# Scale factors of the second normalization in five parts in place of three

### What is the reference?

```python
edge_index = jnp.stack([src, dst])
x = x + _L0_gnn_ref(_layernorm(x, axis=-1), edge_index, L0_gnn_W, L0_gnn_a_left, L0_gnn_a_right)
x = x + _L0_ffn_ref(_layernorm(x, axis=-1)[None], ...)[0]
# inside _L0_ffn_ref
h = (x_flat @ W_gat).reshape(M, HEADS, NUM_EXPERTS)     # 256 -> 16 columns a node, gathered by edge
a_src = (h * att_src).sum(-1)
a_dst = (h * att_dst).sum(-1)
```

### What does the change do?

The list of parts has five entries of ten tiles in place of 20, 20 and 10. The computation of scale factors runs after every second chunk on VectorE, and ScalarE waits for it after every tenth tile. The other lines follow the count of the two semaphores, by two more each.

```diff
-LN_PARTS = [0, 20, 40, 50]
+LN_PARTS = [0, 10, 20, 30, 40, 50]
...
             merge_runs(FFN)
-            rstd(4, 0, TILES)
-            act.wait_ge(variance, 6)
+            rstd(6, 0, TILES)
+            act.wait_ge(variance, 8)
...
-            dve.wait_ge(act_answer, 5)
+            dve.wait_ge(act_answer, 7)
...
-            dve.wait_ge(act_answer, 6)
+            dve.wait_ge(act_answer, 8)
```

### What does the profiler show before the change?

The page is one execution under the profiler, slowest core; times in us unless marked ns, Lnnn a source line. Parts: engine busy times, 40 slices in busy tenths (PEclk is TensorE's granted clock), DMA queues, the critical chain, the costliest instruction groups (busy, mean ns, idle before and its releaser), DMA issues.

```text
span 3421.9 us, 57102 instructions
## 1 busy us (share of the span) xinstructions
PE 2362.1 (69%) x10441; PEld 1616.6 (47%) x10441; DVE 1976.8 (58%) x5031; ACT 1177.7 (34%) x3626; POOL 2011.5 (59%) x2064
## 2 busy tenths in 40 slices
PE   2752377777777777771546888888888889888820
PEld 1431244444444444441435666666666666666520
DVE  8687466666666666666913444444444444444459
ACT  1431133333333333330323444444444444444410
POOL 1000577777777777750037777777777777777500
PEclk9565588888888889885557999999999999999955
DMA  7102444444444444433342222222222222222259
GB/s 199 36 22 48 122 136 132 131 134 132 133 136 133 134 131 133 131 99 78 90 78 43 55 58 54 53 53 54 53 58 57 55 53 53 53 53 54 46 118 267
DMA packets 251424, 312.79 MB, mean 91 GB/s; under 512 B 105388, under 2 KB 196912, under 8 KB 251178
## 3 DMA queue, kind: packets, MB, share of 16 engines
q1 hardware_dynamic: 171402, 177.20, 19.1%
q0 software_dynamic: 79808, 133.69, 18.0%
HBM read 255.31 MB, written 54.14 MB: 90 GB/s over the span
## 4 chain that ended last, share of the span: by engine, by line
POOL 32%; PE 25%; issue 14%; DVE 12%; DMA 3%; ACT 2%; ACTq 1%; DVEq 1%; SPq 1%; POOLq 0%
POOL LOOP L665 32%; PE BANK L1010 16%; PE BANK L970 5%; DVE X L1623 2%; PE BANK L980 1%; DVE FW L1400 1%; DVE RM L1402 1%; PE BANK L935 1%; PE BANK L1029 1%; DVE LOOP L1543 1%; DVE XLR L1396 1%; ACTq L765 1%; ACT XS L804 1%; DVE LOOP L1373 1%; DMA LOOP<-g_table,IDXB 1%
## 5 line engine op out<-in xcount | busy, mean ns | idle before, releaser
L665 POOL DMA_INDIRECT LOOP<-f_table,IDXB x1136 | 1122.0, 988 | 351.2 <-issue 344.1
L665 POOL DMA_INDIRECT LOOP<-g_table,IDXB x880 | 847.9, 964 | 300.2 <-issue 265.6
L1010 PE MATMUL BANK<-LOOP 128*128 128x96 f32 (+1 forms) x4032 | 946.3, 367 | 70.2 <-DVE LOOP L1386 48.3
L1010 PEld LDWEIGHTS BANK<-LOOP 128*128 128x128 f32 x4032 | 665.0, 207 | 277.4 <-issue 144.2
L1396 DVE SCALAR_TENSOR_TENSOR XLR<-XS 32x256 f32<-32x256 f32 (+1 forms) x126 | 52.7, 418 | 743.2 <-ACT XS L804 743.2
L774 ACT ACTIVATE LOOP<-BANK 32x24 f32<-32x24 f32 (+1 forms) x1008 | 268.6, 272 | 543.5 <-PE BANK L1010 531.6
L1019 PE MATMUL BANK<-BODY,LOOP 128*128 (+1 forms) x1088 | 397.5, 486 | 0.0
L766 ACT ACTIVATE LOOP<-ERS 125x12 bf16 (+1 forms) x1008 | 218.2, 217 | 407.8 <-issue 383.2
L1386 DVE TENSOR_TENSOR LOOP<-LOOP,BANK 125x24 f32 x568 | 100.8, 177 | 407.4 <-ACT LOOP L774 340.3
L1373 DVE TENSOR_TENSOR LOOP<-LOOP,BANK 128x512 f32<-128x512 f32 x440 | 297.4, 676 | 0.2 <-ACT LOOP L817 0.2
L980 PE MATMUL BANK<-IDF,EC 128*32 128x128 f32 (+1 forms) x504 | 90.7, 309 | 232.1 <-ACT EC L800 232.1
(11 more groups left out here) (265 smaller groups left out, 3009.3 us busy)
## 6 DMA issues: line engine op xcount, KB each, us to landing
LOOP<-local_rows SPq DMA_DIRECT2D x126, 512.0 KB
y_rows<-ELR SPq DMA_DIRECT2D x68, 375.0 KB
LOOP<-f_table,IDXB POOLq DMA_INDIRECT x1136
BODY<-y_rows SPq DMA_DIRECT2D x18, 896.0 KB
LOOP<-g_table,IDXB POOLq DMA_INDIRECT x880
g_table<-LOOP SPq DMA_DIRECT2D x50, 128.9 KB
LOOP<-y_rows SPq DMA_DIRECT2D x7, 896.0 KB
cont_table<-BODY SPq DMA_DIRECT2D x10, 595.0 KB
```

Source lines behind the costliest of these rows:

```text
L665: pool.indirect_dma_start(out=R[gat][:, a.r, k, s, 0:gat.W0], out_offset=None, in_=table[gat], in_offset=bass.IndirectOffsetOnAxis(ap=IDXB ...
L1010: last = pe.matmul(BANK[:, op_bank(gat, s), 0:n], S[:, s % 4, k, :], rows, start=(k == 0), stop=(k == 1))
```

### How long did it take before?

| | us |
|---|---|
| median of three runs | 3418.77 |
| lowest and highest | 3417.49, 3421.46 |
| the profiled execution's own time | 3424.01 |
| its span in the profile | 3421.9 |
| VectorE's sums of the first and the last chunk end (L1547) | 1603.97, 1712.91 |
| first tile normalized (L707) | 1642.96 |
| last projection copied out (L889) | 1741.44 |
| TensorE, VectorE, ScalarE, GpSimd busy | 2362.1, 1976.8, 1177.7, 2011.5 |

### Faster or slower?

About level: a run takes 0.29% less time than it did.

The changed kernel took 3408.73 us (median of 8 runs, 3403.98 to 3412.91), the kernel before 3418.13 us beside it (8 runs, 3411.96 to 3422.16). The ratio is 0.9971, with a 95% interval of 0.9960 to 0.9982: 9.4 us faster, where 0.2 to 1.0 us were forecast. The profiled executions stand at 3412.74 us after and 3424.01 us before. Every ratio in this document is one of fast runs, and the only run that this leaves out is one of 4756.84 us, of the kernel with the spare operations on VectorE alone, whose other 11 took 3408.72 to 3418.99 us.

A forecast was written before the change was run, and what follows sets the result against it. Two chains, VectorE's chunks and scale factors and ScalarE's and TensorE's tiles, were taken to bound the changed stretch, with the second loop's gathers waiting for its table. A gain of 0.2 to 1.0 us on 3418.77 gave 3418.0 us, range 3413.5 to 3421.5.

The forecast's parts named there:

- What the five parts do where they act: Ahead of the second loop: last chunk's first sum moves from 1708.37 to about 1714.0, tile 40 starts at about the same time.
- The net gain: Stretch up to the last projection's copy: backlog freed, less twice 2.82 us of scale factors, leaves 0.2 to 1.0 us.
- That nothing else changes: After tile 40 the same ten tiles run 18.1 us to the copy's end; no gain counted in the second loop.
- The sum: Changes up to the last projection's copy at 1741.25, added to a gain of 0.2 to 1.0 us on 3418.77 us.
- The strongest way to slower, a later rise of TensorE's clock: Second loop: clock rising 20 us later costs about 7 us, giving 3425 us; chance of slower 0.05.

### Why was the prediction wrong?

The main cause of the 9.4 us: the change puts 20 instructions on VectorE and 2 on ScalarE ahead of the second loop, and the loop, whose code is the same but lies elsewhere, runs faster. With as many spare operations ahead of the loop and the three parts kept, the kernel took 3409.13 us, a ratio of 0.9973 to the kernel before; with as many behind the loop it took 3416.98 us, 1.0002. That the code's place counts shows at the branch back to the loop's start, where VectorE stood 3.26 to 3.67 us in the 15 turns before and 3.86 to 4.21 us after. The time is won on GpSimd, which issues the loop's 1136 gathers one behind the other and waits 1.8 to 2.4 us in all for another engine: the gathers' own time fell from 1122.0 to 1112.4 us between the two profiles.

- **What the five parts do where they act: right.** It was said that the last chunk moves from 1708.37 to about 1714.0 because four computations of scale factors lie ahead of it, and that tile 40 then starts at 1723.1 or up to 0.7 us earlier, next to 1723.35 before. It moved to 1713.14, as one computation over ten tiles took 2.66 us where 2.82 had been put, and tile 40 started at 1722.07, of which 0.25 us was ahead of the stretch already. The net gain, put at 0.2 to 1.0 us, was 1.28 less 0.25, so 1.03 us.
- **That nothing else changes: wrong, and this is the step that failed.** The sum ended with the last projection and put the change of the second loop, 1467 us from first to last gather, at nothing, without a reason. The profiles show it 9.5 us shorter. The loop is bound by GpSimd's gathers, and a gather takes 0.944 us alone and up to 1.39 in these two profiles beside VectorE's operations; 256 took over 1.0 us before and 206 after. Nothing in the change names those instructions.
- **The strongest way to slower, a later rise of TensorE's clock: did not come.** The granted clock from 1800 to 1900 us was 0.82 after and 0.80 before, and over the whole execution its median rose from 0.824 to 0.829. The 7 us that the prediction gave to a later rise counted TensorE's work as if the loop waited for it; GpSimd, which sets the loop's length, waited for TensorE 2.4 us after and 1.8 us before in the whole loop. Whether the higher clock has a part in the gain stays open. It is not needed for most of it: with half of the spare operations ahead of the loop the kernel took 3408.75 us at a median clock of 0.826, and with all of them behind it 3416.98 us at 0.825.
- **The earlier start of the loop is not the cause.** With the table's store issued 1.0 us later the changed kernel took 3408.92 us (0.9975), and the kernel before 3418.95 us (1.0005). By itself this is weak, as the stretch to the first gather varies by as much, and in the profiles with the late store the loop did not begin later. The trial with spare operations is the stronger one: it moves no part at all and has the whole gain.
- **The range, 3413.5 to 3421.5, and the chance of 0.90 for no change** rested on the sum and on three runs of before within 4 us. Eight runs spread over 10 us, and the measured 3408.73 lies 4.8 us below the range.

What stays open: how the place of the code turns into shorter gathers beside VectorE. That VectorE's pauses change with it is seen (those in the loop in which it waited for nothing that the trace shows, the branch apart: 54.6 us in 84 pauses before, 63.1 in 54 after, 63.6 in 56 with the spare operations ahead, 58.7 in 87 with them behind), and that gathers lengthen only beside VectorE is seen in all ten profiles; that the first acts through the second is argued, no run isolates it. It is not that they meet less often: 706 gathers had a VectorE operation beside them before and 717 after, at a mean of 1.014 and 1.000 us. VectorE's pauses grew in sum and the loop is faster, so it is where VectorE's operations fall that would count. With ScalarE's two instructions alone the kernel took 3414.86 us (0.9988) at a pause of 3.60 us at VectorE's branch, against 3.56 before, so the branch's pause on VectorE isn't all of it, if that gain is real: its interval, 0.9978 to 0.9997, ends close to no change. Whether other shifts bring more or less was tried at one point only: 10 and 1 instructions gave 0.9980 (0.9971 to 0.9989), which fits with half the gain and with all of it.

### What carries over to other kernels?

A few instructions added ahead of a long loop can move the loop by a few tenths of a per cent through the place of its code alone; before a gain of that size is put down to a change, add as many spare instructions to the kernel before, and then put them behind the loop. Look first for the engine that hardly waits for another in the loop, here GpSimd with 1.8 us in 1467, and ask what lengthens its own instructions. The gain of this change goes with the place of the code, so another edit ahead of the loop may take it back or add to it, while the 1 us of the parts themselves doesn't hang on that.

### What was not expected of the hardware?

- An indirect gather that GpSimd issues took 0.944 us with VectorE idle, 0.962 at most in any of ten profiles, and up to 1.47 us beside VectorE's operations. Over the 1136 gathers of the loop that adds up, above 0.944 us each, to 49.6 us before and 40.0 us after.
- VectorE stands 3.5 to 4.1 us at the branch of this loop (medians of the ten profiles), ScalarE 3.4 to 3.5, with code that has not changed but for its place, and at least one packet of instructions starts in each of these pauses.
- Shifting the code of one engine gave 0.17% (VectorE) and 0.12% (ScalarE), shifting both 0.27%, each uncertain by 0.1%.
